# A recommendation model on one core: second-layer sums in two other PSUM tiles, and one field of four tiles fetched by SyncE

## The edit

Field 25, the last one, of tiles 4, 7, 10 and 13 is no longer gathered by GpSimd. SyncE writes these tiles' indices to DRAM, loads them into registers eight at a time, copies each row with a DMA of its own from the table to a DRAM scratch, and then brings the 128 rows into `xb` with one DMA, once the tile before has been transposed. The loops of GpSimd and TensorE go over six tiles instead of two. SyncE does this behind its W1 loads.

The second layer's sums go to `tr` and `gr`, so `product2(0)` and `product2(1)` no longer wait for the normalisations of tiles 14 and 15. On ScalarE and VectorE these two normalisations come after `relu1` and `split_y` of tiles 0 and 1 and the splitting of W2. `relu1`, `y_round` and `split_y` are only defined earlier; their text is the same.

```diff
-W2_EARLY = 3
+W2_EARLY = 2
...
+IN_LAST = 2 * (GROUPS[-1][1] - GROUPS[-1][0])
...
+STAGED = tuple(range(4, TILES, 3))
+AT_ONCE = 8
...
+    staged_idx = nc.dram_tensor("staged_idx", (len(STAGED), P), U32, kind="Internal").ap()
+    staged = nc.dram_tensor("staged_rows", (len(STAGED), P, DIM), F32, kind="Internal").ap()
...
         def sums2(par):
 
-            return acc[par]
+            return (tr, gr)[par]
...
-            sp.wait_ge(acc_ready, 2)
+            def staged_field(n, x):
+
+                for p in range(0, P, AT_ONCE):
+                    _, picked = nc.values_load_multi_w_load_instructions(
+                        staged_idx[n:n + 1, p:p + AT_ONCE], engines=[sp.engine], min_val=0, max_val=VOCAB + P - 1,
+                        skip_runtime_bounds_check_because="VectorE wraps negative indices and takes the least of "
+                                                          "each and its last row")
+                    for q, row in enumerate(picked):
+                        sp.dma_start(staged[n, p + q:p + q + 1, :], table[bass.ds(row, 1), :]).then_inc(rows_staged, 16)
+                sp.wait_ge(rows_staged, 16 * P * (n + 1))
+                sp.wait_ge(trans_ready, NG * x)
+                sp.dma_start(xb[:, (CATE - 1) * DIM:CATE * DIM], staged[n, :, :]).then_inc(staged_in, 16)
+
+            sp.wait_ge(idx_step, 5)
+            with nc.allow_non_contiguous_dma(reason="an index to each row"):
+                sp.dma_start(staged_idx.rearrange("n p -> p n"),
+                             idx_all[:, :].rearrange("p (x f) -> p x f", f=CATE)[:, STAGED[0]::3, CATE - 1]
+                             ).then_inc(staged_idx_out, 16)
+            for n in range(COPIES):
+                sp.wait_ge(table_in[n], 16)
+            sp.wait_ge(last_rows_in, 16)
+            sp.wait_ge(staged_idx_out, 16)
+            for n, x in enumerate(STAGED):
+                staged_field(n, x)
...
-            sp.wait_ge(gathered[NG - 1], 16 * 2 * (b - a) * TILES)
+            sp.wait_ge(gathered[NG - 1], 16 * (2 * (b - a) * TILES - len(STAGED)))
             load_h1(sp, 0)
             for k in range(K2):
-                if k == 2:
+                if k == 3:
                     load_h1(sp, 1)
...
-            def gather(x, par, first=False, tied=False):
+            def gather(x, par, first=False, tied=False, fields=CATE):
...
-                    for f in range(2 * a, 2 * b):
+                    for f in range(2 * a, min(2 * b, fields)):
...
-            with pool.Fori(0, (TILES - 2) // 2) as i:
-                for u in range(2):
-                    gather(2 * i + (2 + u), u, tied=True)
+            for x in range(2, STAGED[0]):
+                gather(x, x % 2, tied=True)
+            with pool.Fori(0, (TILES - STAGED[0]) // 6) as i:
+                for u in range(6):
+                    gather(6 * i + (STAGED[0] + u), u % 2, tied=True, fields=CATE - 1 if u % 3 == 0 else CATE)
...
-                pe.wait_ge(gathered[g], n * x + n)
+                pe.wait_ge(gathered[g], n * x + n if landed is None else 16 * landed)
+                if staged_here is not None:
+                    pe.wait_ge(staged_in, 16 * staged_here)
...
-                if isinstance(x, int) and x < 2:
-                    pe.wait_ge(norm_act, TILES - 1 + x)
-                    pe.wait_ge(norm_dve, TILES - 1 + x)
-                else:
+                if not isinstance(x, int) or x >= 2:
...
-            with pe.Fori(0, (TILES - 4) // 2) as i:
-                for u in range(2):
-                    iteration(2 * i + (3 + u), 1 - u)
-            iteration(TILES - 1, 1, LAST, last=True)
+            with pe.Fori(0, (TILES - 4) // 6) as i:
+                for u in range(6):
+                    before = (u + 2) // 3
+                    iteration(6 * i + (3 + u), 1 - u % 2, landed=(6 * IN_LAST - 2) * i + (IN_LAST * (4 + u) - before),
+                              staged_here=2 * i + before if u % 3 == 1 else None)
+            iteration(TILES - 1, 1, LAST, last=True, landed=IN_LAST * TILES - len(STAGED))
...
             def last_features(x):
 
                 factor_hi(x)
                 act.wait_ge(w1_free, W2_AT)
+                act.wait_ge(g1_in, 48)
+                relu1(0, 0)
                 for k in range(W2_EARLY):
                     w2_hi_part(k)
                 late_features_hi(x)
-                root(x - 1)
                 tail_features_hi(x)
-                norm1(x - 1, 0, rooted=True, summed=x)
+                for k in range(W2_EARLY, K2):
+                    w2_hi_part(k)
+                relu1(1, 1)
+                norm1(x - 1, 0, summed=x)
                 h1_store(x - 1)
...
-            act.wait_ge(w1_free, 4)
-            act.wait_ge(g1_in, 48)
-            relu1(0, 0)
-            for k in range(W2_EARLY, K2):
-                w2_hi_part(k)
-            relu1(1, 1)
             norm1(TILES - 1, 1)
...
             def last_features(x):
-
-                def both_lows():
-
-                    turn_h1(1, 1)
-                    late_features_lo(x)
-                    tail_features_lo(x)
 
                 turn_dots(x, x - 1)
                 cate_features(x)
                 cate_pairs(x, lambda: factor_lo(x))
-                norm1(x - 1, 0, both_lows, x)
-                w2_lo_part(0)
-                w2_lo_part(1)
+                split_y(0, 0)
+                for k in range(W2_EARLY):
+                    w2_lo_part(k)
+                late_features_lo(x)
+                tail_features_lo(x)
+                turn_h1(1, 1)
+                for k in range(W2_EARLY, K2):
+                    w2_lo_part(k)
+                split_y(1, 1)
+                turn_h1(2, 0)
+                norm1(x - 1, 0, summed=x)
...
-            split_y(0, 0)
-            for k in range(2, K2):
-                w2_lo_part(k)
             norm1(TILES - 1, 1)
-            turn_h1(2, 0)
-            dve.wait_ge(acc_ready, TILES)
-            split_y(1, 1)
             dve.wait_ge(par_in, 16 * 4)
             add_b2(0, 0)
```

More of the change, by code:

```diff
@@ L266, in build @@
         gathered = [sem(f"gathered{g}") for g in range(NG)]
+        staged_idx_out = sem("staged_idx_out")
+        rows_staged = sem("rows_staged")
+        staged_in = sem("staged_in")
         trans_ready = sem("trans_ready")
@@ L485, in _ @@
             load_h1(sp, 2)
+            sp.wait_ge(h1_out, 16 * (TILES - 2))
+            with sp.Fori(0, TILES - 5) as i:
+                load_h1(sp, i + 3)
             sp.wait_ge(h1_out, 16 * (TILES - 1))
-            with sp.Fori(0, TILES - 4) as i:
-                load_h1(sp, i + 3)
+            load_h1(sp, TILES - 2)
             sp.wait_ge(h1_out, 16 * TILES)
@@ L598, in half_k_tile, with transpose_group @@
                              w1_lo[:, kt, h * HALF:(h + 1) * HALF], kt == 0, kt == KT - 1)
-            def transpose_group(x, g, first=False):
+            def transpose_group(x, g, first=False, landed=None, staged_here=None):
                 a, b = GROUPS[g]
                 n = 16 * 2 * (b - a)
-                pe.wait_ge(gathered[g], n * x + n)
+                pe.wait_ge(gathered[g], n * x + n if landed is None else 16 * landed)
+                if staged_here is not None:
+                    pe.wait_ge(staged_in, 16 * staged_here)
                 if g >= 2:
@@ L683, in _, with share @@
             transpose_group(0, 0, first=True)
-            def share(x, what, first, last):
+            def share(x, what, first, last, landed, staged_here):
                 if what == "own 1":
@@ L691, in share @@
                 elif what == "own 3":
-                    transpose_group(x, 3)
+                    transpose_group(x, 3, landed=landed, staged_here=staged_here)
                 elif what in ("v 3", "v 4", "v 5"):
@@ L718, in k_tile, with iteration @@
                 return done
-            def iteration(x, par, order=STEADY, first=False, last=False):
+            def iteration(x, par, order=STEADY, first=False, last=False, landed=None, staged_here=None):
                 if not isinstance(x, int) or x >= 2:
@@ L728, in iteration @@
                     if isinstance(what, str):
-                        share(x, what, first, last)
+                        share(x, what, first, last, landed, staged_here)
                     elif what < EK:
@@ L922, in w2_hi_part, with relu1, y_round @@
                 nc.scalar.copy(w2_hi[:, k, :], raw_lo[W2_AT + k][:, :]).then_inc(w2_hi_done, 1)
+            def relu1(x, par):
+                t = h1_turned[par]
+                act.wait_ge(t2_ready, x + 1)
+                if not isinstance(x, int) or x >= 1:
+                    act.wait_ge(y_split, Y_PARTS * x)
+                for k in range(K2):
+                    nc.scalar.activation(y[:, k, :], t[:, k * P:(k + 1) * P], ACT.Relu,
+                                         bias=be1_col[:, k:k + 1], scale=g1_col[:, k:k + 1]).then_inc(y_ready, 1)
+                    if k == Y_PART and (not isinstance(x, int) or x >= 2):
```

(18 more changed lines are left out.)

## What the kernel has to compute

```python
cont_emb = emb_table[:13][None] * conts[:, :, None]      # 13 fields, batch 2048
cate_emb = emb_table[cates]                              # 26 fields of 64 numbers, table of 12,500 rows
cc = jnp.concatenate([cont_emb, cate_emb], axis=1)       # 39 fields
gram = jnp.einsum('bfd,bgd->bfg', cc, cc)
pairs = gram[:, ROWS, COLS]                              # 741 pairs
X = jnp.concatenate([cont_emb.reshape(B, -1), cate_emb.reshape(B, -1), pairs], axis=1)
X = relu(layernorm(X @ W1 + b1, ln1_g, ln1_b))           # 1024 wide
X = relu(layernorm(X @ W2 + b2, ln2_g, ln2_b))           # 1024 wide
logit = sigmoid(X @ Wout + bout)
```

## The kernel as it stood

| | |
|---|---|
| measured time | 756.58 us (median of 3) |
| the profiled execution | 756.1 us, its span 754.3 us, mean granted clock 0.984 |
| TensorE busy | 717.5 us (95%) |
| VectorE, ScalarE, GpSimd busy | 613.7 us (81%), 519.9 us (69%), 470.7 us (62%) |
| gathers by GpSimd from the scratch table | 396, 960 ns of one |
| last gather issued | 532.26 us |

### One profiled run, no edit

How to read it: one execution, slowest core, us unless ns; L and a number is a source line. 1 busy time by engine, 2 the same in 40 slices (tenths; PEclk the granted TensorE clock), 3 DMA queues, 4 the chain that set the end, 5 groups by cost and what they waited for, 6 DMA issues and landing times. The chain is left out here.

```text
span 754.3 us, 11930 instructions
## 1 busy us (share of the span) xinstructions
PE 717.5 (95%) x3456; PEld 583.2 (77%) x3456; DVE 613.7 (81%) x1748; ACT 519.9 (69%) x978; POOL 470.7 (62%) x452
## 2 busy tenths in 40 slices
PE   6798889999999999999999999999997999999995
PEld 1557768888888888888888887878876888888884
DVE  6668788888888888888887878878888898887778
ACT  4687877867778688786877878687747456555631
POOL 6777777777777777777777777777200255335531
PEclk9899899999999999999999999999999999999999
DMA  8981111111111111111111111111474210111100
GB/s 311 350 278 25 53 27 54 29 54 27 54 54 26 54 26 54 49 31 54 26 54 26 54 54 27 54 27 55 128 232 147 60 57 28 56 56 50 34 1 1
DMA packets 33253, 53.49 MB, mean 71 GB/s; under 512 B 9907, under 2 KB 18455, under 8 KB 33226
## 3 DMA queue, kind: packets, MB, share of 16 engines
q1 hardware_dynamic: 17408, 31.36, 12.9%
q0 software_dynamic: 13344, 13.21, 7.3%
q10 hardware_dynamic: 2474, 8.61, 2.9%
HBM read 45.17 MB, written 11.63 MB: 75 GB/s over the span
## 5 line engine op out<-in xcount | busy, mean ns | idle before, releaser
L547 POOL DMA_INDIRECT xb<-table_scratch,idx_all x396 | 380.2, 960 | 120.7 <-issue 115.5
L586 PE MATMUL acc<-w_hi,x_hl 128*128 128x512 f32 x416 | 172.3, 414 | 3.7 <-DVE x_hl L1152 3.7
L588 PE MATMUL acc<-w_hi,x_hl 128*128 128x512 f32 x416 | 164.8, 396 | 0.0
L587 PE MATMUL acc<-w_lo,x_hl 128*128 128x512 f32 x416 | 164.2, 395 | 0.0
L570 POOL TENSOR_TENSOR raw_lo<-raw_lo,raw_hi 128x1024 f32<-128x1024 f32 x14 | 33.7, 2406 | 135.9 <-ACT raw_lo L1034 135.9
L586 PE MATMUL acc<-w_hi 128*128 128x512 f32 x256 | 100.6, 393 | 4.5 <-DVE w_lo L1426 3.3
L587 PE MATMUL acc<-w_lo,w_hi 128*128 128x512 f32 x256 | 100.2, 392 | 0.0
L588 PE MATMUL acc<-w_hi,w_lo 128*128 128x512 f32 x256 | 100.2, 391 | 0.0
L822 ACT CAST g_still<-x_hl 64x384 fp32r<-64x384 f32 (+1 forms) x128 | 97.9, 765 | 2.5
L586 PEld LDWEIGHTS acc<-w_hi,x_hl 128*128 128x128 f32 x416 | 79.6, 191 | 19.1 <-issue 3.5
L588 PEld LDWEIGHTS acc<-w_hi,x_hl 128*128 128x128 f32 x416 | 79.2, 190 | 18.1
(11 more groups left out here) (123 smaller groups left out, 1292.2 us busy)
## 6 DMA issues: line engine op xcount, KB each, us to landing
raw_lo<-in_L_rec_W SPq DMA_DIRECT2D x26, 512.0 KB, 5.6
h_scratch<-h_row ACTq DMA_DIRECT2D x16, 512.0 KB
raw_hi<-h_scratch SPq DMA_DIRECT2D x64, 128.0 KB, 2.4
xb<-table_scratch,idx_all POOLq DMA_INDIRECT x396, 2.4
raw_hi<-in_L_rec_W SPq DMA_DIRECT2D x6, 512.0 KB, 5.7
table_scratch<-in_L_rec_emb_table SPq DMA_DIRECT2D x4, 768.0 KB, 8.3
raw_hi<-in_L_rec_b SPq DMA_DIRECT2D x1, 512.0 KB, 3.8
raw_hi<-in_L_rec_ln_g SPq DMA_DIRECT2D x1, 512.0 KB, 5.5
```

The costliest lines, as they stand in the source:

```text
L547: done = nc.gpsimd.indirect_dma_start(out=to, out_offset=None, in_=table, in_offset=at_row)
L586: nc.tensor.matmul(o, a, w, start=first, stop=False)
L587: nc.tensor.matmul(o, a, v, start=False, stop=False)
L588: return nc.tensor.matmul(o, b, w, start=False, stop=last)
```

## Forecast, written ahead of the run

The prediction took TensorE, 95% busy, to bound the kernel; 756.6 us less 3 for gather waits and 5 for the second layer's passage, with SyncE's rows costing nothing, gave 748.6 us, range 744 to 754.

## Measured

New time over old: 1.0551, so slower.

The changed kernel takes 799.38 us (median of 9 runs, 796.38 to 801.20); the kernel before takes 757.18 us beside it (10 runs). The ratio is 1.0551, 95% interval 1.0529 to 1.0574. The prediction was 748.6 us, range 744 to 754. The kernel before was run again beside the experiments, with medians of 757.08 us (13 runs) and 756.84 us (9 runs).

The account below looks back on a forecast made before the run.

Parts of the forecast that it names:

- the price of a row on SyncE: SyncE's staging of 512 rows: estimated 0.55 to 0.75 us a row, so rows come in time and cost nothing.
- the limit: SyncE, free at about 49 us, with tile 13's last group wanted near 470 us: 0.82 us allowed a row.
- The other side: At 1.0 us a row on SyncE, TensorE waits some 90 us, time about 840 us; chance of slower 0.17.
- The gathers: Late in the first layer: four gathers fewer free 5 us of GpSimd, removing TensorE's waits of about 3 us.
- The passage to the second layer: TensorE's idle before late features, third W2 part (1.05 us) and second product, plus lowered clock: net gain about 5 us.
- The wait of 3.27 us before the second product: TensorE idles because the second product's sums lie in tile 15's banks; with other banks the 3.27 us go.
- the clock's fall behind it: TensorE's clock is down after the second product's wait, costing about 1.3 us, which go with sums in other banks.
- The wait before the late features: First product: relu1 and two W2 parts on ScalarE ahead of the late features raise TensorE's wait from 0.6 to about 2.5 us.

## Afterwards

### Why the prediction was wrong

**The main cause.** SyncE fetched the rows of a field more slowly than TensorE worked through the three tiles between two such fields. Moving one field of every third tile from GpSimd to SyncE gave SyncE 128 row copies a field. From one field's arrival to the next it took 111 to 117 us, and the three tiles take 99 us. Tile 4 came in time, and tiles 7, 10 and 13 waited 7.6, 18.1 and 16.1 us, 41.9 us together. Each wait was followed by work at the 1.2 GHz level, an estimated 6 us lost in all. Against that stand 5.4 us of gain that the change would have had without the waits (757.08 - 751.66, from the run that fetched the rows but did not wait for them). The sum is 41.9 + 6 - 5.4 = 42.5 us; the kernel became 42.2 us slower. That the waits alone are almost the same number is chance. With the staged fields four tiles apart instead of three (three fields in place of four) it took 751.0 us, and with 112 rows of 128 it took 755.0 us: the waits were gone in both.

**The step that failed: the price of a row on SyncE.** The prediction put it at 0.55 to 0.75 us, found 0.82 us to be the limit, and concluded that the rows "come in time and cost nothing". What it measured is (510.5 - 47.6) / 512 = 0.90 us. The limit was worked out well: it rests on tile 13's field being wanted near 470 us, and without the waits before it TensorE would have wanted it at 471 us (513.28 - 16.11 - 7.64 - 18.11). At 0.08 us over the limit, 512 rows are 41 us late. What was wrong is one term, seen in pieces in the trace. This row has the transfers' instructions (count, ns min/median/max):

```profile
L480 SPq DMA_DIRECT2D staged_rows<-table_scratch x512: 492/492/2502, 58.6 to 508.7; - x171
```

- The issue of the transfer: 0.49 us, where a transfer of the whole last row in the kernel before, 32 KB, had shown 0.44.
- The register work and the gaps around it: 0.18 us. Rows start 0.675 us apart even inside one load, and no row had shown this.
- The index in a register: 0.11 us (0.91 us for eight).
- Single instructions that took up to 2.5 us instead of 0.5 or 0.9. A stretch of 128 rows took 107 to 114 us, where the three pieces above give 101 (128 x 0.79). Over the four fields that is about 35 us, or 0.07 us a row, nearly the whole of what lay above the limit. Why they took so long is open.
- Once a field, 3 to 4 us for the last row to land, the transfer into `xb` and the next field's first load; once, 9 us for the indices to reach DRAM. This is 0.04 us a row, and the pieces together are 0.79 + 0.07 + 0.04 = 0.90 us.

The pieces that no row had shown were guessed on top of the 0.44 us that had been seen, and the guess was then used as if the margin of 0.07 us between its upper end and the limit were safe. The other side was named in the prediction (1.0 us a row, 840 us) with the right mechanism, but at a chance of 0.17 or less for something that a tenth of a microsecond decided. By the same sum 0.90 us a row gives about 789 us. The other 10 us of the measured 799.4 us are mostly terms that this sum left out or had too large: the 6 us of work at the lower clock, and a passage to the second layer that gave 2.3 us instead of 5.

The Trainium skill, DMA: Bandwidth & Descriptors, section "Issuing engines are not separate DMA queues", says that to issue transfers from several engines saves only the sequencer's time, "which is usually small relative to the DMA itself". This trace shows a case where that time set the pace: 0.675 us of SyncE for a row, 128 times over, while the transfers themselves overlap and only the last one is waited for. The Trainium skill, Perfetto Trace Analysis, section "DMA Instruction — HWDGE (DVE, Sync)", says that the shown time of such an instruction holds the lock wait, the making of descriptors and the semaphore push, not the movement of data. The trace agrees: the instruction shows 0.49 us, and SyncE then waited another 1.2 to 2.6 us for the last row of a field to land.

**The gathers: right.** The prediction expected about 3 us from four gathers fewer. With only the second layer's passage changed the kernel took 754.8 us, and with the staging added but not waited for it took 751.7 us. That is 3.1 us, and TensorE's late waits for gathers (2.5 us before, 3.7 us with the passage alone) were gone.

**The passage to the second layer: right in kind, half in size.** The prediction expected about 5 us. The passage alone gained 2.3 us (757.08 - 754.76). The 5 us was not the sum of the prediction's own terms, which is 3.27 + 1.3 + 1.05 - 1.9 = 3.7 us. The wait of 3.27 us before the second product and the clock's fall behind it went, as forecast. The wait before the late features (the last products of tile 15's first layer) was forecast at 2.5 us and became 3.2 us. The forecast counted what stands ahead of them on ScalarE, but the splitting of two W2 parts stands ahead of them on VectorE as well (2.4 us). In the changed kernel this wait was also followed by 3 us at the lower clock. VectorE's timeline there, with the f_slots rows that TensorE waits for:

```profile
603.67 0.42 DVE L1364 TENSOR_TENSOR w_lo<-raw_lo,w_hi 128x256 fp32r<-128x256 f32 x1 [0.41 <-ACT w_hi L980]
604.63 2.36 DVE L1348 TENSOR_TENSOR w_lo<-raw_lo,w_hi 128x1024 fp32r<-128x1024 f32 x2 [0.53 <-ACT w_hi L959]
606.90 0.55 DVE L1255 TENSOR_TENSOR f_slots<-gr,f_slots 128x384 fp32r<-128x384 f32 x1
607.78 0.28 DVE L1261 TENSOR_TENSOR f_slots<-gr,f_slots 59x128 fp32r<-59x128 f32 x1 [0.33 <-ACT f_slots L887]
```

The late features' high part was ready on ScalarE at 605.9 us, and VectorE came to them at 606.9 us. With no W2 part ahead of them on either engine the wait fell to 0.4 us; how much of that is VectorE's was not tried by itself.

### What to carry to other kernels

Work moved to an engine with free time is a periodic job with a deadline: compare its period with that of what waits for it, by the whole cost of one item (issue, register work, index load, stalls), not by the one instruction that is already in the trace. When the margin is a tenth of a price that nothing has shown, both outcomes are likely, and their sizes are not alike: with rows in time the change gave at most 6 us, with rows up to 18 us late it cost 42. The same fetch every fourth tile instead of every third turned a loss of 5.5% into a gain of 0.9%.

### What the runs showed of the hardware

- A load of indices into SyncE's registers costs by the index: 0.479 us for four, 0.906 us for eight (medians). Two loads of four took 0.96 us, one of eight 0.91 us.
- A copy of one 256-byte row at an address from a register takes SyncE 0.675 us from start to start, of which the transfer's instruction is 0.49 us; single ones took up to 2.5 us. Beyond their medians SyncE's loads and row copies took 34 us in all, nearly all of it in 46 of 576 instructions. The profile names two DMA queues "instruction" (q8 and q14). In the trace 39 of their transfers started while SyncE copied rows, and 27 of them met such a slow instruction within 1 us; moments taken evenly over the same time met one in 23% of cases. This is only a coincidence in time: no run tested whether these transfers are the cause.
- The row copies raised the packets of SyncE's queue from 17408 to 34896, about 34 for each row, and the share of DMA time of GpSimd's gathers from 7.3% to 12.4%; in the run that fetched the rows but did not wait for them the share was 13.2%, and the kernel was still 5.4 us faster than before the change.
- After the waits of 7.6, 18.1 and 16.1 us TensorE's granted clock was 0.50, the 1.2 GHz level, and it rose again 3 to 6 us after work resumed. The wait of 3.2 us before the late features stands in six profiles. In four of them (the changed kernel, rows not waited for, every fourth tile, 112 rows) the clock fell behind it, to a mean of 0.60 to 0.78 over five microseconds; in two (the passage alone, four indices a load) it stayed at 1.00.
